# First tiles of the first attention: where the value bias is added, when the groups are normalised, and identity products on TensorE

### What does this kernel compute?

```python
x = L0_attn_x                                   # (1, 2048, 128)
mod = (_silu(L0_c) @ L0_wmod).reshape(1, 6, 1, -1)
sa, ca, ga, sb, cb, gb = (mod[:, i] for i in range(6))
ga = (2 * (ga >= 0) - 1) * jnp.maximum(jnp.abs(ga), 0.25)   # gb too
h = _layernorm(x) * (1 + ca) + sa
Q, K, V = h @ Wq.T + bq, h @ Wk.T + bk, h @ Wv.T + bv
attn = softmax(causal_mask(Q @ K.T / sqrt(128)))
x = x + ga * (attn @ V)                         # causal attention over 2048 rows
h = _layernorm(x) * (1 + cb) + sb
x = x + gb * _L0_ffn_ref(h, ...)                # coupling network, 3 cycles
# second layer: the same frame, full attention over 2048 rows with a banded
# multiplier on the scores, then 8 experts of which each row takes one
```

### What was edited?

- The value bias is loaded as one row of 128 instead of a broadcast to 128 partitions, and a product of a column of ones with it spreads it in PSUM. VectorE adds it, times the gate, while it moves the values of a group out of PSUM (`fetch_value`); ScalarE no longer copies the values, and GpSimd no longer adds to `xres`.
- On VectorE, `silu_b` comes ahead of the first normalisation, and the statistics and normalisations of groups 1 to 3 are spread over the stretch up to tile 3 instead of standing ahead of tile 0.
- The scores of tiles 0 to 3 are all issued ahead of the loop. The rest of the modulation goes from before tile 0 to tile 3 on TensorE, and its VectorE part from tiles 1 to 3 to tiles 5 to 7. Its weights are loaded behind all of `x`.
- TensorE multiplies the identity by itself where it would wait: 18 products from the start, 4, 8, 7 and 4 more up to the first scores, and 3 in each of tiles 0 to 2.
- Waits and counters are renamed to fit.

```diff
-        SIDE_STEPS = QKV_JOBS + G - 1 - 5
+        FETCHED0 = 3 * G
+        MOD_TILE = 3
+
+        def side_at(i):
+            if i == 0 or i == MOD_TILE:
+                return None
+            j = i + (5 if i < MOD_TILE else 4)
+            return j if j < QKV_JOBS + G - 1 else None
+
+        def is_value(j):
+            return j < QKV_JOBS and j % 4 == 3
+
+        def fetched_ahead(j):
+            return sum(1 for m in range(j) if not is_value(m))
+
...
             for g in range(1, G):
                 sp.dma_start(xres[:, g * TPC:(g + 1) * TPC, :],
                              x_t[:, g * TPC:(g + 1) * TPC, :]).then_inc(ld_x[g], 16)
-                if g == 1:
-                    sp.dma_start(wmod[:, 0, 3 * P:6 * P], wmod0[:, 3 * P:6 * P]).then_inc(ld_wmod[1], 16)
-                    sp.dma_start(wmod[:, 1, :], wmod1).then_inc(ld_wmod[2], 16)
+            sp.dma_start(wmod[:, 0, 3 * P:6 * P], wmod0[:, 3 * P:6 * P]).then_inc(ld_wmod[1], 16)
+            sp.dma_start(wmod[:, 1, :], wmod1).then_inc(ld_wmod[2], 16)
...
-            pool.wait_ge(bias_row_ready, 1)
-            pool.wait_ge(norm_ready, G)
-            for g in range(G):
-                pool.tensor_tensor(xres[:, g * TPC:(g + 1) * TPC, :], xres[:, g * TPC:(g + 1) * TPC, :],
-                                   add0_row[:, :].unsqueeze(1).to_broadcast([P, TPC, P]),
-                                   ALU.add).then_inc(res_biased, 1)
+            pool.memset(attended[:, :, :], 0.0).then_inc(attended_free, 1)
...
-            act.dma_start(bv_row[:, :], bv.partition_broadcast(P)).then_inc(ld_bias0, 16)
+            act.dma_start(bv_row[:, :], bv.rearrange("(a p) -> a p", a=1)).then_inc(ld_bias0, 16)
...
-                elif what == 3:
-                    ins = nc.scalar.activation(v[:, g * TPC:(g + 1) * TPC, :],
-                                               src.rearrange("p (t e) -> p t e", t=TPC), ACT.Copy)
...
             act.wait_ge(mod_ready, 1)
-            for j in range(4):
+            for j in range(3):
                 fetch_side(j)
...
             exp_tile(0)
             exp_tile(1)
             fetch_side(4)
-            act.wait_ge(mod_psum, 2)
-            nc.scalar.activation(mod_raw[:, :, :], bank[7][:, 0:3 * P].rearrange("p (n e) -> p n e", n=3), ACT.Copy)\
-              .then_inc(mod_fetched, 1)
             for i in range(T - 1):
-                if i == 6:
+                j = side_at(i)
+                if j is not None and j >= QKV_JOBS:
                     act.wait_ge(mod_ready, 3)
-                if i < SIDE_STEPS:
-                    fetch_side(5 + i)
-                for j in tiles_ahead(i):
-                    exp_tile(j)
+                if j is not None and not is_value(j):
+                    fetch_side(j)
+                if i == MOD_TILE:
+                    act.wait_ge(mod_psum, 2)
+                    nc.scalar.activation(mod_raw[:, :, :], bank[4][:, 0:3 * P].rearrange("p (n e) -> p n e", n=3),
+                                         ACT.Copy).then_inc(mod_fetched, 1)
+                for t in tiles_ahead(i):
+                    exp_tile(t)
+                if i == 0:
+                    fetch_side(5)
...
             dve.wait_ge(ld_x[0], 16)
             ln_stats(0, 0)
-            ln_norm(0, 0)
             dve.wait_ge(tanh_c_ready, 1)
             dve.wait_ge(ident_ready, 1)
             link(nc.vector.scalar_tensor_tensor(out=silu_col[:, :], in0=tanh_c[:, :], scalar=1.0,
                 last = nc.vector.tensor_scalar(silu_b[:, n, :], ones[:, :], silu_col[:, n:n + 1], 0.5,
                                                ALU.mult, ALU.mult)
             last.then_inc(silu_ready, 1)
+            ln_norm(0, 0)
...
-            dve.wait_ge(ld_bias0, 48)
-            nc.vector.tensor_scalar(bq0_scaled[:, :], bqk0[:, 0:1], SCALE0, None, ALU.mult)
             dve.wait_ge(mod_psum, 1)
             nc.vector.tensor_copy(modc[:, 0, 0:2], bank[1][:, 0:2])
-            nc.vector.tensor_scalar(modp[:, 0, 0:2], bank[1][:, 0:2], 1.0, None, ALU.add).then_inc(mod_ready, 1)
+            nc.vector.tensor_scalar(modp[:, 0, 0:2], bank[1][:, 0:2], 1.0, None, ALU.add)
+            dve.wait_ge(ld_bias0, 48)
+            nc.vector.tensor_scalar(bq0_scaled[:, :], bqk0[:, 0:1], SCALE0, None, ALU.mult).then_inc(mod_ready, 1)
+            dve.wait_ge(ld_x[1], 16)
+            ln_stats(1, 1)
             dve.wait_ge(w0T_ready, 1)
             link(nc.vector.tensor_copy(wvT0_raw[:, :], bank[0][:, 2 * P:3 * P]))
             gate(gate_row[:, 0, :], gate_sign[:, 0, :], gate_mag[:, 0, :], bank[2][:, 0:P])
             nc.vector.tensor_tensor(wqkvT0[:, 2, :], wvT0_raw[:, :], gate_row[:, 0, :], ALU.mult)\
               .then_inc(mod_ready, 1)
-            for g in range(1, G):
-                dve.wait_ge(ld_x[g], 16)
-                ln_stats(g, g)
-            nc.vector.tensor_tensor(add0_row[:, :], bv_row[:, :], gate_row[:, 0, :], ALU.mult)\
+            nc.vector.tensor_tensor(add0_row[:, :], bank[2][:, P:2 * P], gate_row[:, 0, :], ALU.mult)\
               .then_inc(bias_row_ready, 1)
-            for g in range(1, G):
-                ln_norm(g, g)
+
+            def fetch_value(g):
+                dve.wait_ge(side_psum, 4 * g + 4)
+                dve.wait_ge(bias_row_ready, 1)
+                nc.vector.tensor_tensor(v[:, g * TPC:(g + 1) * TPC, :],
+                                        side_bank(4 * g + 3).rearrange("p (t e) -> p t e", t=TPC),
+                                        add0_row[:, :].unsqueeze(1).to_broadcast([P, TPC, P]),
+                                        ALU.add).then_inc(v0_ready, 1)
...
             row_max(0)
             row_max(1)
+            ln_norm(1, 1)
+            fetch_value(0)
             for i in range(T):
                 n = nchunks(i)
                 for c in range(min(2, n)):
                     fetch_pT(i, c)
                 for j in tiles_ahead(i):
                     row_max(j)
+                j = side_at(i)
+                if j is not None and is_value(j):
+                    fetch_value(j // 4)
                 for c in range(2, n):
                     fetch_pT(i, c)
-                if i == 1:
+                if i in (0, 2):
+                    dve.wait_ge(ld_x[2 + i // 2], 16)
+                    ln_stats(2 + i // 2, 2 + i // 2)
+                if i in (1, 3):
+                    ln_norm(2 + i // 2, 2 + i // 2)
+                if i == MOD_TILE + 2:
                     other_modulation()
-                if i == 2:
+                if i == MOD_TILE + 3:
                     other_gates()
-                if i == 3:
+                if i == MOD_TILE + 4:
                     net_weights()
                 if i == T - 3:
                     context_part(0)
+                if i == T - 2:
                     context_part(1)
-                if i == T - 2:
+                if i == T - 1:
                     context_part(2)
                 if i == T - 1:
...
                 dve.wait_ge(attn_psum, i + 1)
-                dve.wait_ge(res_biased, i // TPC + 1)
...
+            def stay_warm(b, n):
+                for _ in range(n):
+                    mm(bank[b][:, 0:P], ident[:, :], ident[:, :], start=True, stop=True)
+
             pe.wait_ge(ident_ready, 1)
+            stay_warm(3, 18)
             pe.wait_ge(ld_attn0, 48)
             for n in range(3):
                 last = tr(bank[0][:, n * P:(n + 1) * P], wqkv0_raw[:, n, :], ident[:, :])
             last.then_inc(w0T_psum, 1)
+            stay_warm(3, 4)
+            pe.wait_ge(ld_bias0, 48)
+            mm(bank[2][:, P:2 * P], ones[0:1, :], bv_row[:, :], start=True, stop=True)
+            pe.wait_ge(silu_ready, 1)
+            pe.wait_ge(ld_wmod[0], 16)
+            mod_row(bank[2][:, 0:P], 0, 2)
+            mod_column(bank[1][:, 0:1], 0, 0)
+            mod_column(bank[1][:, 1:2], 0, 1).then_inc(mod_psum, 1)
+            stay_warm(3, 8)
...
             def side_job(j):
                 if j > 4:
-                    pe.wait_ge(side_ready, j)
+                    if j == MOD_TILE + 5:
+                        pe.wait_ge(mod_fetched, 1)
+                    elif is_value(j - 1):
+                        pe.wait_ge(v0_ready, j // 4)
+                    if not is_value(j - 1):
+                        pe.wait_ge(side_ready, fetched_ahead(j))
...
             side_job(0)
+            stay_warm(3, 7)
             pe.wait_ge(w0T_ready, 1)
             pe.wait_ge(side_ready, 1)
             side_job(1)
...
             def mod_rest():
                 pe.wait_ge(ld_wmod[1], 16)
                 pe.wait_ge(ld_wmod[2], 16)
+                pe.wait_ge(v0_ready, 2)
                 for k, (n, j) in enumerate(REST):
-                    mod_column(bank[7][:, k:k + 1], n, j)
-                mod_row(bank[7][:, P:2 * P], 1, 2)
-                mod_row(bank[7][:, 2 * P:3 * P], 1, 5).then_inc(mod_psum, 1)
+                    mod_column(bank[4][:, k:k + 1], n, j)
```

(54 more changed lines are left out.)

### What does the profiler show before the change?

How to read it: one execution, slowest core, us unless ns; L and a number is a source line. 1 busy time by engine, 2 the same in 40 slices (tenths; PEclk the granted TensorE clock), 3 DMA queues, 4 the chain that set the end, 5 groups by cost and what they waited for, 6 DMA issues and landing times.

```text
span 364.8 us, 5628 instructions
## 1 busy us (share of the span) xinstructions
PE 340.1 (93%) x1985; PEld 240.8 (66%) x1985; DVE 282.3 (77%) x628; ACT 227.4 (62%) x321; POOL 63.5 (17%) x105
## 2 busy tenths in 40 slices
PE   0899899999999789988989999999999999999996
PEld 0667586788777223473567777777777779876555
DVE  3758968768875456588999999899989998638763
ACT  1244344254341656666799888888888889556462
POOL 3380101001001000071122200422242223001000
PEclk9989999999999999999999999999999999999999
DMA  5600000011100152200000000000000000000102
GB/s 172 169 3 2 0 3 1 2 29 31 29 0 2 29 116 65 51 1 0 0 2 3 0 0 0 0 0 2 0 0 0 0 0 2 0 3 0 31 29 57
DMA packets 12020, 7.58 MB, mean 21 GB/s; under 512 B 4440, under 2 KB 10336, under 8 KB 12000
## 3 DMA queue, kind: packets, MB, share of 16 engines
q1 hardware_dynamic: 11280, 7.25, 7.8%
q10 hardware_dynamic: 720, 0.07, 0.1%
HBM read 3.12 MB, written 1.05 MB: 11 GB/s over the span
## 4 chain that ended last, share of the span: by engine, by line
PE 84%; ACT 7%; DVE 6%; DMA 1%; issue 1%; POOL 0%; ACTq 0%
PE b L1548 15%; PE sc L1528 13%; PE b L1333 8%; PE turn L1539 7%; PE sc L1308 7%; PE sc L1588 3%; PE sc L1374 3%; PE turn L1605 2%; PE b L1605 2%; PE turn L1320 2%; PE turn L1281 2%; PE b L1320 2%; PE turn L1381 2%; PE turn L1386 1%; PE b L1588 1%; ACT probs L707 1%
## 5 line engine op out<-in xcount | busy, mean ns | idle before, releaser
L1548 PE MATMUL b<-v,pT 128*128 128x128 f32 x512 | 62.5, 275 | 0.0
L1548 PEld LDWEIGHTS b<-v,pT 128*128 128x128 f32 x512 | 59.8, 192 | 0.6 <-issue 0.5
L1073 DVE TENSOR_SCALAR band<-scores 128x2048 uint8<-128x2048 f32 (+1 forms) x51 | 56.9, 1170 | 0.9 <-ACT scores L668 0.9
L1528 PE MATMUL sc<-ybuf,qbuf 128*128 128x512 f32 x120 | 54.0, 593 | 0.0
L668 ACT ACTIVATE scores<-sc 128x1024 f32<-128x1024 f32 x32 | 32.7, 1027 | 17.4 <-PE sc L1528 14.5
L1333 PE MATMUL b<-v,pT 128*128 128x128 f32 x272 | 36.3, 280 | 1.9 <-DVE pT L921 1.9
L718 ACT ACTIVATE pT<-turn 128x1024 f32<-128x1024 f32 x32 | 32.8, 1025 | 6.0 <-PE turn L1539 6.0
L1333 PEld LDWEIGHTS b<-v,pT 128*128 128x128 f32 x272 | 32.8, 192 | 5.5 <-DVE pT L921 3.1
L1528 PEld LDWEIGHTS sc<-ybuf,qbuf 128*128 128x128 f32 x120 | 21.8, 191 | 22.0 <-issue 22.0
L1539 PEld LDWEIGHTS turn<-ident,probs 128*128 128x128 f32 x256 | 29.4, 141 | 9.8 <-issue 7.9
L1539 PE MATMUL turn<-ident,probs 128*128 128x128 f32 x256 | 33.3, 273 | 1.4 <-ACT pT L718 1.2
(11 more groups left out here) (271 smaller groups left out, 580.0 us busy)
## 6 DMA issues: line engine op xcount, KB each, us to landing
qT<-ybuf SPq DMA_DIRECT2D x24, 128.0 KB, 2.3
xres<-in_L_attn_x SPq DMA_DIRECT2D x4, 256.0 KB, 7.8
out<-xres SPq DMA_DIRECT2D x4, 256.0 KB, 2.3
wmod<-in_L_wmod SPq DMA_DIRECT2D x2, 192.0 KB, 5.7
wmod<-in_L_wmod SPq DMA_DIRECT2D x1, 384.0 KB, 7.8
wfc_raw<-in_L_ffn_w_fc SPq DMA_DIRECT2D x4, 64.0 KB
wpr_raw<-in_L_ffn_w_proj SPq DMA_DIRECT2D x1, 256.0 KB
wqkv<-in_L_attn_W_qkv SPq DMA_DIRECT2D x1, 192.0 KB, 4.2
```

What stands on the lines that cost most here:

```text
L1073: last = nc.vector.tensor_scalar(steps8[:, k, a:b], scores[:, u, a:b], BAND_EDGES[k] / SCALE1, float(BAND_FLIPS[k]), ALU.is_ge, ALU.mult)
L1528: last = mm(bank[c], qbuf[:, u, :], kT[:, c * C:(c + 1) * C], start=True, stop=True)
L1548: last = mm(bank[6 + u][:, 0:P], pT[:, k // TPC, k % TPC, :], v[:, k, :], start=(k == 0), stop=(k == T - 1))
```

### What were the times without the change?

| | us |
|---|---|
| median of 3 runs (lowest, highest) | 369.79 (368.63, 369.92) |
| the profiled execution's own time | 367.07 |
| its span in the trace | 364.8 |
| TensorE busy (share of the span) | 340.1 (93%) |
| VectorE busy | 282.3 (77%) |
| ScalarE busy | 227.4 (62%) |
| GpSimd busy | 63.5 (17%) |
| TensorE, mean granted clock | 0.993 of full |

### What did the forecast say?

The prediction took half-speed TensorE to bound the kernel up to about 26 us, VectorE from about 28.6 to 40.3 us, then TensorE. It summed 3.4 + 2.4 - 1.2 = 4.6 us won, so 365.2 us, range 361.5 to 368.6 us.

### What happened to the run time?

Run time went up by 0.57%.

The changed kernel takes 370.87 us (median of 20 runs, 367.39 to 373.02), the kernel before 369.88 us (median of 20 runs beside it, 365.57 to 372.11). The ratio is 1.0057, with a 95% interval of 1.0032 to 1.0083: slower by a little over half a per cent. In a second comparison on another chip it was 1.0033 (0.9997 to 1.0070). Ratios and intervals in this document are taken over the executions in the fast state alone, so they are not the quotients of the medians (1.0027 for this pair).

The account below looks back on a forecast made before the run.

Parts of the forecast that it names:

- The first scores near 16 us, 3.4 us won: Opening: first score product starts near 16 us, between about 14 and 18, instead of 19.44; 3.4 us won.
- a weight load that took 7.2 us: Opening: TensorE must still wait for Wv, issued at 2.7 us, landing 7.2 us later; little expected of early identity products.
- Up to about 26 us TensorE works at half speed.: Kernel start: two 128x512 products take 2.05 us at 13.29 us and 1.02 us at 26.65 us.
- 2.4 us more from VectorE up to tile 4: Behind the first scores: VectorE has some 18.4 us of work, against 20.8 us elapsed before; 2.4 us more won.
- The deferred work gives back about 1 us: Later tiles: 4.2 us of deferred VectorE work falls where VectorE has 2 us of room in 10; about 1 us lost.
- What is won before 40.3 us stays won: From 40.3 us on TensorE is solid (9.70 of 9.70 us), so earlier gains should last to the end.

### Why was the prediction wrong?

I forecast 365.2 us and a gain of 4.6 us; the time is 370.87 us against 369.88 us, with a ratio of 1.0057 (1.0032 to 1.0083). **The main cause of the loss: the change puts the modulation, gates and network weights in tiles 5 to 7 on VectorE, and lays so much other work behind the first row maximum that VectorE has no room for them there.** The other work is the normalisations of three groups, the statistics of two, and the value additions. With the modulation, gates and network weights in tiles 9 to 11 instead, and nothing else altered, the coupling network behind the first attention started at 112.96 us instead of 114.78 us, the span at the highest clock was 363.0 to 363.1 us instead of 365.3 to 365.4 us, and the ratio to the kernel before 0.9997 instead of 1.0057.

That explains the loss, but not why the forecast gain is missing: with this work out of the way the kernels are level. The sum was 3.4 us from an earlier first score, 2.4 us from VectorE up to tile 4, and 1.2 us given back. Up to tile 4 I had 5.8 us, and 3.1 us were measured. Of these, 0.86 us is order, and about 1.5 us is a fall of the clock that the profiled execution of the kernel before happened to have. By this estimate some 0.7 us are left; with 2.3 us given back that makes a loss of 1.6 us, against the 2 us by which the spans at the highest clock differ.

1. **The first scores near 16 us, 3.4 us won.** Right in kind: 17.08 us, 2.4 us won. But the reasons were off. I had TensorE wait for a weight load that took 7.2 us; it took 3.4 us after. And I gave the gain to TensorE's clock. With all identity products taken out, the first scores came at 16.66 us on the chain, against 17.25 us with them, and the network 0.4 us later, in an execution whose clock fell at 31 to 34 us; with the products alone added to the kernel before, the first row maximum stayed at 21.41 us. It was the new order of work that moved it from 21.39 to 17.56 us: the normalisations no longer stand ahead of it on VectorE.

2. **"Up to about 26 us TensorE works at half speed."** Misread. The q products at 13.29 us are at half speed, but four transposes at 20.36 us took 0.61 us, and the same four after the change 0.60 us: at 20 us the clock was up. It fell once, with 0.53 granted in 22 to 24 us, after TensorE had been short of work in 18 to 20 us (1.31 us busy of 2.00). Falls of this kind come in some executions and not in others: the kernel before has spans from 363.2 us at clock 0.998 and more to 366 us at 0.99. I took a fall that one profile shows (span 364.8 us, against 363.3 us without any) for a fixed cost of the opening that the change would remove. The Trainium skill, "TensorE: Matmul & The Clock Gate", section "What's actually happening", says that the window over which the clock's monitor watches TensorE is free-running and does not restart with the kernel. The spread over equal executions agrees: the clock was 0.975 to 1.0 for the kernel before, and the 18 identity products at 1.83 us took 5.62, 5.79, 5.90 and 6.84 us in four profiles whose kernels are the same up to there.

3. **2.4 us more from VectorE up to tile 4.** This term was the furthest off. From the first scores to tile 4's value products, the stretch that I had summed, the kernel before takes 20.84 us and the changed kernel 20.12 us: 0.7 us won, less than the 0.86 us of a side job (a piece of the q, k and v work for a later group) that merely comes later. So nothing was won there. I had set work (18.4 us) against elapsed time. VectorE was busy for 15.9 us of the 20.12 us and waited for TensorE for most of the rest; on the chain that ended last TensorE stands almost alone up to 32.5 us, and VectorE from there to 37.2 us.

4. **The deferred work gives back about 1 us** (1.2 us in the sum). This term turned the result into a loss. It gave back 2.3 us: the lead was 3.1 us at tile 4 and 0.8 us at tile 10's scores. I had taken the 2 us in 10 that VectorE was idle for room. Its order decides, though: the work stands in front of copies and a row maximum on which TensorE's next work hangs. These are VectorE's lines in tile 7 of the changed kernel (timeline: start us, us, line, operation, tiles):

```profile
51.62 0.69 DVE L875 TENSOR_TENSOR v<-turn,add_row 128x512 f32<-128x512 f32 x1
52.23 0.27 DVE L895 TENSOR_SCALAR w4b<-ones,w4s 64x128 f32<-64x128 f32 x1
...
53.89 0.28 DVE L910 TENSOR_SCALAR bv_b<-ones,bqkv 128x128 f32<-128x128 f32 x1
...
54.85 0.87 DVE L814 BATCH_NORM_STATS2 st<-xres 128x6 f32<-128x128 f32 x4
55.76 0.38 DVE L818 BATCH_NORM_AGGREGATE mv<-st 128x2 f32<-128x6 f32 x4
56.05 0.66 DVE L936 COPY pT<-turn 128x512 f32<-128x512 f32 x1
```

And the chain of what ended last behind them:

```profile
56.14 1.17 DVE pT L936 x2
57.31 1.54 DVE mx L925 x3
58.87 0.17 DVE negmax L929
59.06 0.79 ACT probs L585 x2
59.90 0.65 PE b L1361 x4
```

   From 51.62 to 56.05 us stand the value addition (which ScalarE did before), the network weights (1.9 us), the tile's own division and the statistics of group 1; the copy of the next tile's probabilities, for which TensorE waits 0.2 us, comes behind them. Tile 9's row maximum comes later still, and the chain goes from it over the exponential to TensorE at 59.90 us. Up to the score products of tile 10, counted from the first row maximum, VectorE is busy for 38.8 us of 44.5 us; before it was 31.5 us of 41.5 us. The Trainium skill, "PSUM — Partial Sum Buffer", section "Engine vs sequencer instructions", calls VectorE's queue strict FIFO, and this timeline agrees. The same deferral in the kernel before gave back only 1.0 us of 1.55 us and left the time level (ratio 0.9984; at the highest clock the one execution had 362.2 us, against 363.2 to 363.7 us without it), so it is the sum of the additions, not the place alone, that costs.

5. **What is won before 40.3 us stays won.** Only where TensorE stays full. With the deferred work in tiles 9 to 11 it did: 2.8 us ahead of the kernel before at tile 4 and at tile 10's scores, and 1.8 us at the network, with 0.86 us of the difference being the later side job.

6. **The clock in the network** was not in the forecast. In the profiled pair the kernels are level at the network, and the 1.7 us of the spans arise at 127 to 131 us, where 0.50 was granted. This doesn't explain the loss by itself: the profiled kernel before paid for a fall too, in its opening, and in the executions at clock 0.998 and more the changed kernel is still 2 us behind (365.3 to 365.4 against 363.2 to 363.7 us). Whether the change, or its identity products, also makes falls in the network more frequent is open. Without the nine products in tiles 0 to 2 all six executions had a clock of 0.990 or less, and none of the runs shows why.

What remains open besides is the share of the value additions: with ScalarE copying the values again, and no bias added, the network started 0.5 us earlier, but the spans at the highest clock stayed at 365.4 to 365.7 us. How the loss is shared among the other additions (normalisations, statistics, identity products) was not measured one by one.

### What carries over to other kernels?

Before work is moved into a stretch because an engine is idle there for a fifth of the time, look at what stands behind it in that engine's order: in tile 7, 4.4 us of VectorE's time, 1.9 us of it deferred work, stood before a copy and a row maximum that TensorE needed, and moving three calls four tiles on was worth 1.8 us. A lead in the opening counts only where the pacing engine has less work in all; work moved from ahead of the first tile to behind it comes due. And where the time of a kernel spreads with the granted clock, compare the executions without a fall, and don't take a fall that one profile shows for part of the kernel.

### What was not expected of the hardware?

- Identity products from 1.83 us on brought TensorE to full speed early (10 instructions in 2 to 4 us, 17 in 4 to 6 us), but the products themselves filled the chain up to the first scores, and their speed was worth at most 0.4 us at the network.
- The recorded clock doesn't show the slow opening: it reads 1.00 in all of 0 to 20 us of the kernel before, where two products of one shape took 2.05 us at 13.29 us, and 1.02 us at 26.65 us. There the duration of an instruction tells its speed, and the mean clock of an execution leaves that stretch out.
- With the products added to the kernel before, TensorE ran early, had less to do at 20 us (1.11 us busy of 2.00), and had 0.50 granted in 22 to 28 us, longer than the kernel before had its low clock (0.69 in 21 to 24 us, 0.67 in 24 to 26.3 us). Products ahead of a wait didn't protect the stretch behind it.
- Taking out nine small products at 20 to 28 us left the first attention as long as it was (97.3 against 97.5 us from the first scores to the network), and in the profiled execution the clock in the network was low for longer (0.50 to 0.84 in the four rows from 124 to 140 us, where the changed kernel has 0.94 and 0.63 in the first two and 1.00 behind).
